# Scores and values of six local-attention layers as 64x32 tiles of TensorE instead of zero-padded 128x32 ones, with new orders on all engines

### Which function is being tuned?

```python
DIM, DEPTH, HEADS, DIM_HEAD, WINDOW, QK_SCALE = 128, 6, 16, 64, 32, 8.0

def local_attention(q, k, v):          # windows w of 32 tokens
    ...
    bk2, bv2 = (look(bk), look(bv))    # the window before and this one: 64 keys
    ...
    sim = jnp.einsum('bhwie,bhwje->bhwij', bq, bk2) * QK_SCALE
    sim = jnp.where(mask, -jnp.finfo(sim.dtype).max, sim)
    attn = jax.nn.softmax(sim, -1)
    out = jnp.einsum('bhwij,bhwje->bhwie', attn, bv2)
    return out.reshape(b, h, n, d)

def attn_layer(x, Wqkv, qs, ksc, Wo):
    ...
    q = l2norm(q) * qs
    k = l2norm(k) * ksc
    ...                                # rotary tables
    return local_attention(q, k, v).transpose(0, 2, 1, 3).reshape(b, n, INNER) @ Wo

def ffn_layer(x, g, bln, W1, b1, W2, b2):
    mu = x.mean(-1, keepdims=True)
    var = ((x - mu) ** 2).mean(-1, keepdims=True)
    xn = (x - mu) / jnp.sqrt(var + 1e-05) * g + bln
    ...
    return a * jax.nn.gelu(gate, approximate=False) @ W2 + b2

for i in range(DEPTH):
    x = attn_layer(shift_tokens(x), ...) + x
    x = ffn_layer(shift_tokens(x), ...) + x
```

### What does the change do?

- kT and V2 lose their zero blocks, and the memsets of them. Each product is split into one for each head (a = 0, 1): 64 rows, 32 columns, 64 streamed elements. The two heads of a chunk write to different PSUM banks, so a bank now holds the even or the odd heads. The mask goes in by 8 products of a 64x32 tile instead of 2 of 128x128.
- All scores of a step are one burst of 64 products (`scores(n)`), all values another; before, each had two bursts of 16. Between the bursts stand projections, turns, the output product or the feed-forward products.
- `take_kT` is one ACT copy for a half, where two were.
- The sum of the softmax goes in two pairwise additions on POOL (512 and 256 elements wide) and one reduction on DVE over 16 elements for each head, where DVE had two reductions of 512 elements.
- The root for the feed-forward norm leaves the shared chain of q and k roots: POOL adds eps and takes one power of -0.5.
- The turned probabilities share PSUM (PO, now two banks) with the values; the orders of all engines and the opening are rearranged.

```diff
-        kT = sb("kT", [P, 2, NCH, WINDOW + OWN * P])
-        V2 = sb("V2", [P, 2, WINS, 2, NCH, D1])
+        kT = sb("kT", [P, NCH, WINDOW + OWN * P])
+        V2 = sb("V2", [P, 2, WINS, NCH, D1])
...
-                    for a in range(2):
-                        r = slice(D1 * a, D1 * a + D1)
-                        ins = act.activation(kT[r, a, 4 * h:4 * h + 4, WINDOW + P * u:WINDOW + P * u + P],
-                                             chunks(PS[r, h, :]), ACT.Copy)
-                    ins.then_inc(s["kT_kept"], 1)
+                    act.activation(kT[:, 4 * h:4 * h + 4, WINDOW + P * u:WINDOW + P * u + P],
+                                   chunks(PS[:, h, :]), ACT.Copy).then_inc(s["kT_kept"], 1)
...
-                    pe.matmul(heads(PS[:, g, :]), identb[:], mask[:, v:v + 1, :].broadcast_to([P, HEADS // 2, D1]),
-                              start=True, stop=False, skip_group_check=True)
-                    for c in range(4 * g, 4 * g + 4):
                         for w in range(WINS):
                             r, k = WINDOW * w, P * u + WINDOW * w
-                            mm = pe.matmul(PS[r:r + WINDOW, g, (c % 4) * P:(c % 4) * P + P], qT[:, c, r:r + WINDOW],
-                                           kT[:, :, c, k:k + D1], start=False, stop=(c % 4 == 3),
-                                           skip_group_check=True)
+                            for a in range(2):
+                                mm = pe.matmul(PS[r:r + WINDOW, a, c * D1:c * D1 + D1], qT[rows_of(a), c, r:r + WINDOW],
+                                               kT[rows_of(a), c, k:k + D1], start=False, stop=(c == NCH - 1),
+                                               skip_group_check=True)
...
+                    for w in range(WINS):
+                        v = 0 if first and w == 0 else 1
+                        for a in range(2):
+                            pe.matmul(heads(PS[WINDOW * w:WINDOW * w + WINDOW, a, :]),
+                                      identb[rows_of(a), D1 * a:D1 * a + WINDOW],
+                                      mask[rows_of(a), v:v + 1, :].broadcast_to([D1, NCH, D1]),
+                                      start=True, stop=False, skip_group_check=True)
...
-                            mm = pe.matmul(PO[r:r + WINDOW, (c % 4) * P:(c % 4) * P + P], TP[:, c, r:r + WINDOW],
-                                           V2[:, i[n] % 2, w, :, c, :], start=True, stop=True, skip_group_check=True)
+                            for a in range(2):
+                                mm = pe.matmul(PO[r:r + WINDOW, a, c * D1:c * D1 + D1], TP[rows_of(a), c, r:r + WINDOW],
+                                               V2[rows_of(a), i[n] % 2, w, c, :], start=True, stop=True,
+                                               skip_group_check=True)
...
+                def root_x(m):
+                    pool.wait_ge(s["x_kept"], i[m] + 1)
+                    ch.do(pool.tensor_scalar(vx[:], mv[:, i[m] % 2, 1:2], LN_EPS, None, ALU.add))
+                    pool.tensor_tensor(rx[:, i[m] % 2], vx[:], half[:], ALU.pow).then_inc(s["x_rooted"], 1)
...
+                    ch.do(pool.tensor_tensor(E32[:], e[:, :, 0:32], e[:, :, 32:64], ALU.add))
+                    pool.tensor_tensor(E16[:], E32[:, :, 0:16], E32[:, :, 16:32], ALU.add).then_inc(s["half_summed"], 1)
...
-                def add_up(n, g):
-                    dve.wait_ge(*at("exp_done", i[n], g))
-                    ch.mark(dve.tensor_reduce(den[:, 8 * g:8 * g + 8], heads(bank(E, g)), AX_X, ALU.add))
+                def add_up(n):
+                    dve.wait_ge(s["half_summed"], i[n] + 1)
+                    dve.tensor_reduce(den[:], E16[:], AX_X, ALU.add).then_inc(s["summed_up"], 1)
```

More of the change, by code:

```diff
@@ L1759, in first_part @@
                 def first_part(n):
+                    if whole(n - 3):
+                        take_xn(n - 3)
+                    if real(n + 1) and n + 1 > 0:
+                        square_k(n + 1, 0)
+                    if whole(n - 3):
+                        gelu(n - 3)
+                        weights(n - 3)
+                    if real(n):
+                        take_v(n, 0)
+                        take_kT(n, 1)
+                        take_v(n, 1)
+                        take_kT(n, 0)
                     if whole(n - 1):
+                        take_oT(n - 1, 0)
                         take_oT(n - 1, 1)
                     if whole(n):
+                        exps(n, 0)
+                    if whole(n + 1):
+                        take_qT(n + 1, 0)
+                    if whole(n):
                         exps(n, 1)
-                        take_p(n, 0)
                     if whole(n + 2) and n + 2 > 0:
@@ L1770, in first_part, with second_part @@
                         square_q(n + 2, 0)
-                    if whole(n + 1):
-                        take_qT(n + 1, 0)
+                    if whole(n):
+                        take_p(n, 0)
+                        take_p(n, 1)
+                    if real(n + 2) and n + 2 > 0:
+                        square_k(n + 2, 1)
+                def second_part(n):
+                    if whole(n - 1):
+                        take_p(n - 1, 0)
+                    if whole(n):
+                        take_qT(n, 0)
+                        take_qT(n, 1)
+                    if whole(n + 1) and n + 1 > 0:
+                        square_q(n + 1, 0)
+                    if real(n + 1) and n + 1 > 0:
+                        square_k(n + 1, 1)
+                    if real(n):
+                        take_kT(n, 1)
                     if whole(n - 2):
                         take_xn(n - 2)
[L1775 to L1782, removed]
                         gelu(n - 2)
                         weights(n - 2)
+                    if real(n + 1) and n + 1 > 0:
+                        square_k(n + 1, 0)
+                    if real(n):
+                        take_kT(n, 0)
                     if real(n + 1):
[L1786 to L1796, removed]
+                        take_v(n + 1, 1)
+                    if whole(n - 1):
+                        take_oT(n - 1, 0)
+                        take_oT(n - 1, 1)
                     if whole(n):
@@ new lines, in scores, with begin_scores @@
+                    if half != 0:
+                        mm.then_inc(s["s_ready"], 1)
+                    for g in range(2):
+                        in_PS[g] = [at("z_ready", i[n], g)]
+                def begin_scores(n):
+                    first = n == 0 or steps[n - 1][0] < steps[n][0]
+                    if n == 0:
+                        pe.wait_ge(s["zeroed"], 2)
+                    for g in range(2):
+                        pe.wait_ge(*at("qT_kept", i[n], g))
+                        pe.wait_ge(*at("kT_kept", n, g))
+                    for g in range(2):
+                        if in_PS[g] not in ([at("qT_kept", i[n], g)], [at("kT_kept", n, g)]):
+                            free(in_PS, g)
+                    for w in range(WINS):
+                        v = 0 if first and w == 0 else 1
+                        for a in range(2):
+                            pe.matmul(heads(PS[WINDOW * w:WINDOW * w + WINDOW, a, :]),
+                                      identb[rows_of(a), D1 * a:D1 * a + WINDOW],
+                                      mask[rows_of(a), v:v + 1, :].broadcast_to([D1, NCH, D1]),
+                                      start=True, stop=False, skip_group_check=True)
@@ new lines, in turn_p, with values @@
+                def turn_p(n, g):
+                    for a in range(2):
+                        pe.wait_ge(*at("exp_done", i[n], a))
+                    turn(PO, in_PO, g, E, "p_turned", [at("p_kept", i[n], g)])
+                def values(n, half=None):
+                    if half != 1:
+                        pe.wait_ge(v2_in[i[n] % 2], 16 * V2_DMAS * (i[n] // 2 + 1))
+                        for g in range(2):
+                            pe.wait_ge(*at("p_kept", i[n], g))
+                    for c in range(NCH if half is None else 4 * half + 4)[4 * (half or 0):]:
@@ L1952, in output @@
+                    if half != 0:
+                        mm.then_inc(s["o_ready"], 1)
+                    for a in range(2):
+                        in_PO[a] = [at("on_ready", i[n], a)]
                 def output(n):
@@ L1994, in first_part @@
                 def first_part(n):
+                    if real(n):
+                        turn_k(n, 0)
+                    if whole(n - 1):
+                        turn_p(n - 1, 1)
+                        turn_p(n - 1, 0)
+                    if whole(n - 3):
+                        turn_xn(n - 3)
+                    if real(n):
+                        turn_k(n, 1)
                     if real(n + 1) and n + 1 > 0:
@@ L2027, in first_part @@
                         turn_q(n + 1, 0)
+                    if whole(n - 2):
+                        turn_xf(n - 2)
```

(83 more changed lines are left out.)

391 lines of the change are left out of this document (128 added, 263 removed).

### Where does the old version spend its time?

One profiled execution on the slowest core, in us unless ns is written; L12 is line 12 of the kernel. 1 busy time (PEld: TensorE's weight loads), 2 busy tenths in 40 slices (PEclk: granted clock), 3 DMA queues, 4 the chain that ended last, 5 costly groups with the idle time before them and its releaser, 6 DMA issues. The chain is left out here.

```text
span 936.1 us, 24390 instructions; the slowest of 8 cores (926.2 to 936.1 us)
## 1 busy us (share of the span) xinstructions
PE 826.1 (88%) x9472; PEld 583.2 (62%) x9472; DVE 751.5 (80%) x1557; ACT 610.4 (65%) x1105; POOL 468.4 (50%) x750
## 2 busy tenths in 40 slices
PE   3698888879999756998999899989998999999984
PEld 1326666646666633676777677767776776677763
DVE  6998889038888766889888988898889889988752
ACT  3847788856555214666787677767777877777740
POOL 3247245551110438675657556755665575557510
PEclk9999999989999969999999999999999999999995
DMA  6600000000000311122233224321442144112300
GB/s 186 170 2 2 2 2 3 2 1 1 1 1 2 113 45 46 47 52 66 66 121 100 60 63 136 95 64 49 136 105 55 48 143 107 47 47 58 81 1 18
DMA packets 38232, 54.88 MB, mean 59 GB/s; under 512 B 7648, under 2 KB 20446, under 8 KB 37342
## 3 DMA queue, kind: packets, MB, share of 16 engines
q1 hardware_dynamic: 31350, 42.76, 17.4%
q10 hardware_dynamic: 6760, 10.48, 3.4%
HBM read 21.42 MB, written 0.33 MB: 23 GB/s over the span
## 5 line engine op out<-in xcount | busy, mean ns | idle before, releaser
L1872 PE MATMUL PR<-Wqkv,XA 128*128 128x512 f32 x360 | 184.6, 623 | 9.3 <-ACT sqb L1689 7.7
L870 DVE TENSOR_REDUCE mxh<-pS 128x1 f32<-128x512 f32 x160 | 98.6, 681 | 11.4 <-PE pS L665 11.1
L1584 POOL TENSOR_TENSOR qc<-qc,t2q 128x512 f32<-128x512 f32 x60 | 76.0, 1286 | 54.1 <-DVE t2q L2137 54.0
L574 ACT ACTIVATE PT<-pE 128x512 f32<-128x512 f32 x160 | 83.1, 607 | 18.1 <-PE pE L678 17.9
L1872 PEld LDWEIGHTS PR<-Wqkv,XA 128*128 128x128 f32 x360 | 60.4, 194 | 53.1 <-issue 35.9
L1603 POOL TENSOR_TENSOR tn<-rr 128x33 f32<-128x33 f32 (+2 forms) x33 | 7.9, 239 | 155.3 <-DVE rr L138 155.3
L1584 POOL TENSOR_TENSOR kc<-kc,t2k 128x512 f32<-128x512 f32 x60 | 75.3, 1277 | 0.0
L1719 ACT ACTIVATE kT<-PS 64x512 f32<-64x512 f32 x120 | 70.7, 589 | 7.0 <-PE PS L1888 6.2
L1725 ACT ACTIVATE oT<-PR 128x512 f32<-128x512 f32 x60 | 35.8, 597 | 46.1 <-PE PR L1888 46.1
L1947 PE MATMUL PO<-V,TP 128*32 128x128 f32 x1920 | 64.8, 276 | 0.1
L1916 PE MATMUL PS<-kT,qT 128*32 128x128 f32 x1920 | 64.9, 276 | 0.0
(11 more groups left out here) (291 smaller groups left out, 2165.2 us busy)
## 6 DMA issues: line engine op xcount, KB each, us to landing
V<-V SPq DMA_DIRECT2D x180, 128.0 KB, 2.3
V<-V SPq DMA_DIRECT2D x120, 64.0 KB, 2.0
Wqkv<-in_L_ffn_Wqkv ACTq DMA_DIRECT2D x4, 1536.0 KB, 6.5
Wqkv<-in_L_ffn_Wqkv SPq DMA_DIRECT2D x2, 1536.0 KB, 8.9
Wo<-in_L_ffn_Wo ACTq DMA_DIRECT2D x4, 512.0 KB, 7.7
W<-in_L_ffn_W ACTq DMA_DIRECT2D x4, 341.0 KB
Wo<-in_L_ffn_Wo SPq DMA_DIRECT2D x2, 512.0 KB, 10.8
W<-in_L_ffn_W SPq DMA_DIRECT2D x2, 341.0 KB
```

The lines of the kernel that those rows point to most:

```text
L574: act.activation(PT[:, (n * HEADS + h) % RING, 4 * part:4 * part + 4], pE[:, e % BANKS], ACT.Exp, scale=SCALE0).then_inc(s["exp_done"], 1)
L870: dve.tensor_reduce(mxh[:, h, a:a + 1], pS[:, j % BANKS, :], AX_X, ALU.max).then_inc(s["max_done"], 1)
L1584: ins = pool.tensor_tensor(dst, dst, halves(t2[:])[:, :, e, :], ALU.add)
L1872: pe.matmul(PR[:, h, :], tile(XA, n), Wqkv[:, l % 2, c:c + 512], start=True, stop=True)\
```

### How long did it take before?

| what | before |
|---|---|
| time, median of 3 | 939.34 us (937.41 to 960.2) |
| the profiled execution's own time | 937.86 us |
| its span, slowest core (4) | 936.1 us |
| spans of cores 0, 2, 4, 6 | 934.2, 933.3, 936.1, 935.2 us |
| spans of cores 1, 3, 5, 7 | 928.1, 927.0, 926.2, 927.6 us |
| busy over the span: PE / DVE / ACT / POOL | 88% / 80% / 65% / 50% |
| FFN layers fill | about 370 us to the end |

### Faster or slower?

New time over old: 1.0418, so slower.

| what | before | after |
|---|---|---|
| time, median | 947.72 us over all 4 runs beside it | 978.66 us |
| ratio | 1 | 1.0418 (95% interval 1.0343 to 1.0493) |
| span of the slowest core (4) | 936.1 us | 974.7 us |
| spans of cores 0, 2, 4, 6 (first plan) | 933.3 to 936.1 us | 969.3 to 974.7 us |
| spans of cores 1, 3, 5, 7 (second plan) | 926.2 to 928.1 us | 936.3 to 943.6 us |

The medians hold runs in which one die had a lower clock too, so the ratio is taken from the others. The kernel became slower by 4.2%: the even cores, one of which is the slowest, took 34 to 39 us longer, the odd ones 9 to 17 us.

The account below looks back on a forecast made before the run. PE was taken to bound the kernel; 1.9 us gained a step, less half a us or so in waits, was put at 1.2 us net, times 30 is 36 us, less a little at the seam: 905 us, range 870 to 975.

Parts of the forecast that it names:

- PE bounds the local-attention layers, 18.2 us a step: FFN layers: PE busy 97.5 of every 100 us at clock 1.00, DVE next at 89.6; a step takes 18.2 us.
- The wider packing brings a burst of scores or values from 2.16 to 1.4 us: Scores and values on PE: 128 half-stream instructions on eight tiles at 10 to 12 ns each, 0.75 us gained twice.
- by tile count alone: Scores and values on PE: a burst would cost about 0.6 us, a figure the prediction did not adopt.
- the 0.4 foretold: Mask products on PE: 0.4 us gained a step, from 0.76 us.
- the 1.9 in the sum: PE's step: 0.75 us gained twice in scores and values, and 0.4 us at the mask.
- The others follow, DVE falls to 15.3 us a step, POOL gains 2.2 us: Other engines, per step: DVE falls from 16.3 to 15.3 us, under PE's 16.3; POOL gains about 2.2 on 12.
- Half a us is lost to exposed waits, the step falls by 1.2 us: Longer joint softmax steps: waits take half a us or so of the gain, leaving 1.2 us a step net.
- The strongest way to the other side: Scores and values: narrow instructions still every 32 ns, 4.1 us a burst, ending near 985 us; slower by over 2%: 0.28.

### Why was the prediction wrong?

The main cause of the slowdown is that TensorE starves for instructions. The change doubles the product instructions of scores and values (a core has 13,492 matmul instructions in place of 9,472, with as many weight loads) and puts them into bursts of 256 instructions that last 1.4 us. Instructions arrive in blocks of 256, 16 KB each, and a burst can use up a block before the next has landed. Between 400 and 900 us PE of the slowest core stood still for 32.5 us in 19 gaps that wait for no other engine; all 19, fifteen of them inside bursts, stand at the same place of a block and end 1.2 to 1.7 us after an instruction packet. With half the instructions in the bursts and nearly the old array work (one product of 128 elements for the two heads of a chunk, their separation left out), 0.7 us of such gaps were left and the time fell from 978.7 to 955.0 us; with half the instructions and 64 elements, to 932.4 us. The bursts of a step took 3.77 us in the first of these runs, 2.13 us in the second and 3.11 us after the change. By estimate, on a straight line between the two runs, the changed kernel without starved gaps would take 946 us. Starving then makes some 33 of the 40 us that were lost, and the 905 us foretold would have been missed without it too, by about 40 us.

**PE bounds the local-attention layers, 18.2 us a step.** Right for the kernel before, 97.5 us busy in 100.

**The wider packing brings a burst of scores or values from 2.16 to 1.4 us.** Near on the array: 1.5 us for values and 1.7 us for scores, 12 to 13.5 ns a record (a product is two) where the old form took 34. The 10 to 12 ns were an estimate without a row behind them, so that they came near is in part luck. The 0.6 us put beside them "by tile count alone" does not come out of its own rows: twice the instructions, half the stream and twice the tiles make 1.1 us of 2.16. The 32 to 36 ns seen before were no limit of the rate: one product of 64 elements on four tiles came every 17 ns, with 128 elements every 31 ns. The mask gave 0.35 us of the 0.4 foretold. Counted from start to start, both bursts and the mask of a step fell from 4.68 to 3.34 us, 1.3 us of the 1.9 in the sum. The Trainium skill says in "TensorEngine Tiling (Array Packing)", section "Instruction Overhead", that each matmul has about 60 cycles of overhead, so that a stream of 1 costs as much as one of 60. At 2.4 GHz that page's figure would be 25 ns, by estimate; with eight tiles in turn the records here came every 11 ns (128 in 1.41 us), so it does not limit the array as a whole.

**The others follow, DVE falls to 15.3 us a step, POOL gains 2.2 us.** This step failed, though the loss of reductions was right (two of 680 ns became one of 403). DVE's busy time of a step rose from 16.6 to 17.2 us, above the 17.0 us that the forecast needed for the whole step; POOL gained 2.8 us. Two instructions of DVE grew: the floor of the sums from 182 to 1131 ns and the normed x from 367 to 966 ns, 1.55 us a step together, more than the reductions gave back. Their rows in the kernel before, 500 to 700 us:

```profile
L2199 DVE TENSOR_SCALAR xn<-xm,rr 128x128 f32<-128x128 f32 x11 | 4.0, 367 | 0.0
L2182 DVE TENSOR_SCALAR ss<-ss 128x33 f32<-128x33 f32 x11 | 2.0, 182 | 1.5
```

The trace after shows them under long POOL instructions, with which they end: the floor under the k addition in ten of ten steps, the normed x under the new pairwise sum in nine of ten (518 to 1319 ns), and 275 ns in the one step where POOL ran no addition. The Trainium skill, "SBUF — State Buffer", section "SBUF: two separate sides", says that VectorE in its two-port modes and GpSimd share one pair of ports as an exclusive lock, held for a whole instruction. The trace agrees, with 1131 ns beside a POOL addition and 181 ns without one; in which mode VectorE ran is not seen in it. The collision at the floor is not what cost the time: with POOL's addition moved away the floor took 181 ns and the kernel 979.6 us as before. What the collisions cost together was not isolated.

**Half a us is lost to exposed waits, the step falls by 1.2 us.** This is the term of the sum that failed: it was mis-sized, and idle time for want of instructions was not in it. Idle time of PE rose by 1.8 us a step, not by half a us, 1.3 us of it starved, and the step became 1.1 us longer. The rest of the term was too small as well. With no starved time at all and 1.0 us less burst work than after the change (one product of 64 elements for two heads), the step without a layer change was still 17.3 us, against 17.87 before; after the change such steps without a gap took 17.7 us. The new orders close a ring through PE, DVE and the power on POOL: PE waited 25.1 us for other engines between 400 and 900 us, 10.0 us of it for the normed x, 4.5 us for POOL's q and 4.1 us for ACT's copy; in the kernel before it waited 15.4 us. With one product of 128 elements for two heads and without starving, the even cores, which follow the first plan, took 18 us more than before and the odd ones, which follow the second, the same: it is the first plan's order that loses. Moving POOL's addition along the ring gained nothing (979.6 us), or lost 8 us where one product served two heads (932.4 to 940.4 us), and cutting the bursts in halves made the kernel slower (1010.2 us). Which instruction of the ring closes it was not isolated.

**The strongest way to the other side: a supply of instructions that gives one narrow product every 32 ns, 985 us, with chance 0.28.** This side came true, 978.7 us, by another mechanism, so that the nearness of 985 is luck. The rate inside a burst has no such limit. The limit is in the supply of blocks, and it costs not a fixed amount for each product but gaps of 0.7 to 4.9 us where a block ends in or near a burst. What failed here is that the instruction count had a price only through the rate seen in the old bursts. The trace of before had the packets (78 of 16 KB, about one for 256 instructions) and the time in which a block is used, 7.1 us at the least; a burst of 256 instructions in 1.4 us could have been set against it.

The sum, from the slowest core's step: bursts and mask -1.3 us, other PE work +0.7 us by difference, idle +1.8 us, of which 1.3 us starved: +1.1 us, from 18.44 to 19.55 us (each product counted from its start to the next one's). The prediction had nothing for other PE work. In the two runs with one product for two heads, at a clock of nearly 1.00, the same difference is about 0.4 us; the rest fits the stretches at the lower clock, and neither was followed further. Thirty such steps are 33 of the 38.6 us between the spans; the rest lies at the two ends of the layers and was not followed.

### What carries over to other kernels?

Count instructions as well as array time: before products are split, look for the shortest time in which 256 instructions in a row pass (weight loads count). Here kernels in which it was 6.8 us or more had no such gap on these cores, one with 5.4 us had two small ones, and with 2.9 us PE starved for 32.5 us in 500; keep slow work in each such run. Look for gaps with no releaser inside a burst, and number the instructions: gaps at one remainder tell of the supply, not of the schedule. When work goes to POOL, look at what DVE does at the same moment, and at which chain the moved work joins. Look at both plans of a kernel: where the order of one had a loss of 18 us, that of the other had none.

### What did the runs show of the hardware?

- PE's instructions came as 16 KB packets, a block of 256 instructions each. A gap at a block's end closed 1.2 to 1.7 us after the packet's end. The 19 starved ends were reached 2.9 to 8.2 us after the end before them, thirteen of them after 6.0 us or less. In one of the six later ones the DMA engines were full of weights (share 1.0 before the packet began), in the five others the share was 0.05 to 0.2, and why those packets came late stays open.
- After a starved gap of 4.85 us the granted clock stood at 0.50, the lower level, for 6.8 us; after gaps of 3.94, 2.82 and 1.97 us, for 3.4 us each; after one of 2.27 us it did not fall. In the kernel before it was 1.00 from 400 to 900 us.
- Products of 64x32 tiles over eight tiles came every 11 to 13.5 ns, weight loads included; one product form of four tiles took 17 ns with 64 streamed elements (12.1 us for 704) and 31 ns with 128 (21.5 us for 704).
- Empty waits on PE, 51 ns each in the records, followed each other every 106 ns; groups of nine left PE idle for mostly 0.4 to 0.6 us.
- A DVE floor of 32 elements in a row took 1131 ns beside a POOL addition and 181 ns without one.
